# Reordering the delta-rule attention stage: gates, decays, fillers and products

### What is the reference?

```python
k, q, v = causal_conv_silu(x @ Wk), ...(x @ Wq), ...(x @ Wv)
# rotary, then k, q scaled to unit length
beta  = sigmoid(x @ bw + bb)
alpha = exp(-exp(A_log) * softplus(x @ gkw + gkb + dt_bias))
def step(S, inp):                       # S: 64 x 64 for each head
    ot = q @ S + D_param * sum(q * k) * v
    S_new = alpha * (S - beta * outer(k, k @ S)) + beta * outer(k, v)
g = x @ Wg
o = g * silu(o * rsqrt(mean(o * o) + EPS) * onorm_w)
out = o @ Wo
```

### What does the change do?

Of the gate products (x @ Wg), two more of the eight now stand ahead of the last comparison. GpSimd multiplies A's upper rows and G's lower rows with the decays, and clears G's first row; VectorE did this. VectorE's work on row scales is put in another order. Behind the query lengths TensorE waits until ten steps of the upper solve are counted and then multiplies idle data six times (the fillers). The own product of a block stands ahead of the lower and the upper products, both lower solves are put together, and turns and projections follow later; ScalarE's copies, squares and table loads are put in the order that goes with it.

```diff
--- before.py
+++ after.py
@@ -297,7 +297,7 @@
         LENGTHS = SUBS * 2 * HEADS
         first = part([P, KD, D], o_at)
 
-        GATES_BESIDE = {HC - 2: range(2), HC: range(2, HC)}
+        GATES_BESIDE = {HC - 2: range(2), HC - 1: range(2, 4), HC: range(4, HC)}
         O_STEPS = 4
         CONV_TAPS = 2 * (CONV - 1)
         PADS, CLEARED, FIRST_RAWS = 2, 4, 3
@@ -376,6 +376,15 @@
                 pool.tensor_scalar(decay[:, t, 0:t], decay[:, t - 1, 0:t], ALPHA[:, t:t + 1], None,
                                    ALU.mult).then_inc(decay_step, 1)
 
+            pool.wait_ge(decay_step, L - 1)
+            pool.wait_ge(k_step, 1)
+            own = a_rows[:, HALF:L]
+            pool.tensor_tensor(own, own, decay[:, HALF:L], ALU.mult).then_inc(decay_step, 1)
+            pool.wait_ge(k_step, 2)
+            own = g_rows[:, 1:HALF]
+            pool.tensor_tensor(own, own, decay[:, 0:HALF - 1], ALU.mult).then_inc(decay_step, 1)
+            pool.memset(g_rows[:, 0:1], 0.0).then_inc(decay_step, 1)
+
         @block.tensor
         def _(pe):
             def gate_inputs():
@@ -392,6 +401,8 @@
                     pe.wait_ge(loads.g, 16)
                     pe.wait_ge(raw_copied, FIRST_RAWS + HC - 1)
                 if c == 2:
+                    pe.wait_ge(v_acted, HC - 1)
+                if c == 4:
                     pe.wait_ge(v_acted, HC)
                 for k in range(KD):
                     mm = pe.matmul(ps[:, c // 2, (c % 2) * N:(c % 2 + 1) * N], mem.w_g[:, k, c * P:(c + 1) * P],
@@ -490,6 +501,8 @@
                                    start=(k == 0), stop=(k == KD - 1))
             mm.then_inc(ffn_summed, 1)
             lengths()
+            pe.wait_ge(solved_high, 10)
+            mem.keep_warm(pe, ps[:, E_BANK, 0:IDLE], 6)
 
             def of_tokens(s, bank, matrix, values, start, stop, heads=range(HEADS)):
 
@@ -540,21 +553,18 @@
                                        gated[s][:, c, :], start=(c == 0 and m == 0), stop=(c == HC - 1 and m == KD - 1))
                 if behind == HC:
                     mm.then_inc(out_summed, 1)
-
-
+            attend_own(0)
             solve_low(0)
-            attend_own(0)
+            solve_low(1)
             attend(0, 0)
             attend(0, 1)
-            solve_low(1)
             attend_own(1)
+            attend(1, 0)
             turn(0, 0)
-            attend(1, 0)
             turn(0, 1)
             attend(1, 1)
-            project_out(0, 0, 7)
+            project_out(0, 0, 8)
             turn(1, 0)
-            project_out(0, 7, 8)
             turn(1, 1)
             pe.wait_ge(o_added, 1)
             moe.pe_mean(pe, 0)
@@ -696,24 +706,23 @@
                 act.wait_ge(o_turned, 2 * s + half + 1)
                 act.activation(o_act[s][:, half * BANK:(half + 1) * BANK], ps[:, TURNED + 2 * s + half, :],
                                ACT.Silu, scale=vec[:, cols["onorm"]:cols["onorm"] + 1]).then_inc(o_acted, 1)
-
             keep_low(0)
             square_o(0, 0)
             square_o(0, 1)
+            keep_low(1)
             root_o(0)
             act.preload_act_table(ACT.Silu)
-            keep_low(1)
             silu_o(0, 0)
             square_o(1, 0)
             silu_o(0, 1)
+            square_o(1, 1)
             act.preload_act_table(ACT.Sqrt)
-            square_o(1, 1)
             root_o(1)
             act.preload_act_table(ACT.Silu)
             silu_o(1, 0)
             silu_o(1, 1)
+            moe.norm.square(act, 0)
             act.preload_act_table_set(LOG_AND_EXP)
-            moe.norm.square(act, 0)
             moe.norm.invert_root(act, 0)
             act.preload_act_table(ACT.Sqrt)
             moe.act_hidden(act, 0)
@@ -807,9 +816,9 @@
 
             dve.wait_ge(score_kept, HC)
             dve.transpose(a_flat, scores[:, 0:L].rearrange("p r s h -> p (r s h)")).then_inc(turned_back, 1)
-            dve.transpose(g_flat, scores[:, L:2 * L].rearrange("p r s h -> p (r s h)")).then_inc(turned_back, 1)
             dve.wait_ge(turned_back, 1)
             dve.tensor_scalar(K_LEN, diagonal(a_flat), EPS6, None, ALU.add).then_inc(k_step, 1)
+            dve.transpose(g_flat, scores[:, L:2 * L].rearrange("p r s h -> p (r s h)")).then_inc(turned_back, 1)
             dve.wait_ge(turned_back, 2)
             dve.tensor_scalar(OWN, diagonal(g_flat), vec[:, cols["Dp"]:cols["Dp"] + 1], None,
                               ALU.mult).then_inc(k_step, 1)
@@ -826,35 +835,31 @@
             dve.tensor_tensor(low_rows, low_rows, decay[:, 0:HALF], ALU.mult).then_inc(a_step, 1)
             dve.wait_ge(k_step, 3)
             dve.tensor_tensor(ROW, BETA, K_INV2, ALU.mult).then_inc(k_step, 1)
-            dve.tensor_tensor(a_rows[:, HALF:L], a_rows[:, HALF:L], decay[:, HALF:L], ALU.mult).then_inc(a_step, 1)
+            own = g_rows[:, HALF:L]
+            dve.tensor_tensor(own, own, decay[:, HALF - 1:L - 1], ALU.mult).then_inc(g_step, 1)
             dve.wait_ge(k_step, 4)
             dve.wait_ge(a_step, 1)
             own = low_rows[:, :, 0:HALF]
             dve.tensor_tensor(own, own, ROW[:, 0:HALF].unsqueeze(2).broadcast_to([P, HALF, HALF]),
                               ALU.mult).then_inc(a_step, 1)
             dve.wait_ge(a_step, 2)
+            low_product_of(0)
+            dve.wait_ge(k_rooted, 1)
+            dve.tensor_tensor(COLUMN, BETA, K_INV, ALU.mult).then_inc(k_step, 1)
+            low_subtract_of(0)
+            dve.wait_ge(k_step, 2)
+            dve.tensor_tensor(OWN, OWN, K_INV, ALU.mult).then_inc(k_step, 1)
+            low_product_of(1)
+            low_subtract_of(1)
+            low_product_of(2)
+            dve.wait_ge(decay_step, L)
             own = a_rows[:, HALF:L]
             dve.tensor_tensor(own, own, ROW[:, HALF:L].unsqueeze(2).broadcast_to([P, L - HALF, L]),
                               ALU.mult).then_inc(a_step, 1)
-            dve.wait_ge(a_step, 3)
-            low_product_of(0)
-            dve.wait_ge(k_step, 2)
-            own = g_rows[:, HALF:L]
-            dve.tensor_tensor(own, own, decay[:, HALF - 1:L - 1], ALU.mult).then_inc(g_step, 1)
-            low_subtract_of(0)
-            dve.wait_ge(k_rooted, 1)
-            dve.tensor_tensor(COLUMN, BETA, K_INV, ALU.mult).then_inc(k_step, 1)
-            low_product_of(1)
-            dve.tensor_tensor(OWN, OWN, K_INV, ALU.mult).then_inc(k_step, 1)
-            low_subtract_of(1)
-            own = g_rows[:, 1:HALF]
-            dve.tensor_tensor(own, own, decay[:, 0:HALF - 1], ALU.mult).then_inc(g_step, 1)
-            low_product_of(2)
-            dve.memset(g_rows[:, 0:1], 0.0).then_inc(g_step, 1)
             dve.wait_ge(k_step, 6)
             dve.transpose(OWN_OF_TOKEN, OWN).then_inc(own_turned, 1)
             low_subtract_of(2)
-            dve.wait_ge(g_step, 3)
+            dve.wait_ge(decay_step, L + 2)
             dve.wait_ge(kq_ready, HC)
             by_row = table.rearrange("p s h t -> p t (s h)")
             dve.transpose(by_row[:, 0:HALF], g_rows[:, 0:HALF]).then_inc(table_ready, 1)
@@ -862,7 +867,8 @@
             for k in range(3, LEAD - 1):
                 low_subtract_of(k)
                 low_product_of(k + 1)
-            dve.wait_ge(a_step, 4)
+            dve.wait_ge(a_step, 3)
+            dve.wait_ge(g_step, 1)
             for k, t in enumerate(range(L - 2, HALF - 1, -1)):
                 low = k + LEAD
                 solve_product(dve, g_rows, L, high_product, t, solved_high, k)
@@ -892,7 +898,7 @@
             own = g_rows[:, HALF:L, HALF:L]
             dve.tensor_tensor(own, own, COLUMN[:, HALF:L].unsqueeze(1).broadcast_to([P, L - HALF, L - HALF]),
                               ALU.mult).then_inc(g_step, 1)
-            dve.wait_ge(g_step, 4)
+            dve.wait_ge(g_step, 2)
             dve.transpose(by_row[:, HALF:L], g_rows[:, HALF:L]).then_inc(table_ready, 1)
 
             def of_heads(x):
@@ -930,7 +936,6 @@
                 dst = hT[:, :, s * P:(s + 1) * P]
                 dve.tensor_tensor(dst, dst, ps[:, 2 * s, 0:KD * P].rearrange("p (a b) -> p a b", a=KD),
                                   ALU.add).then_inc(o_added, 1)
-
             sum_heads(0)
             scale_heads(0)
             gate_heads(0, 0)
```

### What does the profiler show before the change?

How to read it: one execution, slowest core, us unless ns; L and a number is a source line. 1 busy time by engine, 2 the same in 40 slices (tenths; PEclk the granted TensorE clock), 3 DMA queues, 4 the chain that set the end, 5 groups by cost and what they waited for, 6 DMA issues and landing times.

```text
span 266.7 us, 6056 instructions; the slowest of 8 cores (263.4 to 266.7 us)
## 1 busy us (share of the span) xinstructions
PE 243.7 (91%) x2404; PEld 216.0 (81%) x2404; DVE 173.0 (65%) x377; ACT 160.4 (60%) x380; POOL 102.1 (38%) x119
## 2 busy tenths in 40 slices
PE   5898999999598496998999999999999999899994
PEld 3676878887487375788899999999999898789983
DVE  0002789999799964361640873246679898989972
ACT  1012585877435934665454524055599789999994
POOL 0009578820000000002440351130334999999920
PEclk9999999999869669999999999999999999999999
DMA  7999992000760000000996000000260000720001
GB/s 144 361 318 290 362 296 93 4 0 2 189 227 1 0 5 2 5 0 0 233 294 266 2 0 2 0 4 0 64 255 2 0 1 18 95 50 4 0 2 39
DMA packets 7403, 24.22 MB, mean 91 GB/s; under 512 B 896, under 2 KB 2880, under 8 KB 6608
## 3 DMA queue, kind: packets, MB, share of 16 engines
q1 hardware_dynamic: 7376, 23.85, 29.8%
HBM read 23.55 MB, written 0.29 MB: 89 GB/s over the span
## 4 chain that ended last, share of the span: by engine, by line
PE 43%; DVE 6%; ACT 1%; issue 1%; POOL 0%; ACTq 0%; DVEq 0%; POOLq 0%
PE ps_layers L1086 10%; PE ps_layers L1098 9%; PE ps_layers L1072 3%; PE ps_layers L1350 3%; PE ps_layers L1412 3%; PE ps_layers L1323 2%; DVE scratch L1665 2%; PE ps_layers L1056 2%; PE ps_layers L1434 1%; PE ps_layers L1354 1%; PE ps_layers L1410 1%; DVE ps_layers L1607 1%; PE ps_layers L136 1%; PE ps_layers L119 1%; PE ps_layers L1339 1%
## 5 line engine op out<-in xcount | busy, mean ns | idle before, releaser
L1569 ACT ACTIVATE scratch<-scratch 128x124 f32<-128x124 f32 x128 | 39.0, 393 | 3.0 <-DVE scratch L1665 2.2
L1205 POOL TENSOR_TENSOR scratch<-scratch 128x512 f32<-128x512 f32 x16 | 20.0, 1274 | 47.8 <-DVE scratch L1179 44.3
L1665 DVE TENSOR_TENSOR_SCAN scratch<-scratch,ps_layers 128x512 f32<-128x512 f32 x32 | 37.5, 1206 | 1.2 <-PE ps_layers L1410 0.5
L1729 POOL MEMSET scratch<- 128x48 f32 x1 | 0.1, 145 | 69.4 <-POOLq L279 69.4
L739 DVE SCALAR_TENSOR_TENSOR scratch<-scratch,vec 128x256 f32<-128x256 f32 x48 | 21.9, 509 | 3.8 <-ACT scratch L578 2.2
L409 PE MATMUL ps_layers<-scratch 128*128 128x256 f32 x96 | 22.5, 381 | 0.3 <-ACT scratch L606 0.3
L376 POOL TENSOR_SCALAR scratch<-scratch 128x1 f32<-128x1 f32 (+30 forms) x31 | 18.2, 588 | 7.1 <-ACT scratch L640 4.3
L409 PEld LDWEIGHTS ps_layers<-scratch 128*128 128x128 f32 x96 | 17.6, 190 | 3.3 <-ACT scratch L606 0.7
L1179 DVE SCALAR_TENSOR_TENSOR scratch<-scratch,ps_layers 128x512 f32<-128x512 f32 x16 | 10.3, 683 | 15.2 <-ACT scratch L1130 15.2
L1755 POOL TENSOR_TENSOR scratch<-scratch,w_up_early 128x512 f32<-128x512 f32 x16 | 17.3, 1091 | 7.4 <-DVE scratch L1665 7.1
L1755 POOL TENSOR_TENSOR scratch<-scratch,w_down_early 128x512 f32<-128x512 f32 (+1 forms) x16 | 16.2, 1039 | 1.2 <-DVE scratch L1665 0.5
(11 more groups left out here) (252 smaller groups left out, 568.0 us busy)
## 6 DMA issues: line engine op xcount, KB each, us to landing
scratch<-in_Wkqv SPq DMA_DIRECT2D x1, 3072.0 KB, 18.0
scratch<-in_x_and_W SPq DMA_DIRECT2D x4, 512.0 KB, 8.3
w_up_early<-in_W_up SPq DMA_DIRECT2D x4, 512.0 KB, 19.9
w_down_early<-in_W_down SPq DMA_DIRECT2D x4, 512.0 KB, 8.3
scratch<-in_W_up SPq DMA_DIRECT2D x4, 512.0 KB, 9.9
scratch<-in_W_down SPq DMA_DIRECT2D x4, 512.0 KB, 12.4
scratch<-in_Wg SPq DMA_DIRECT2D x1, 1024.0 KB, 21.1
scratch<-in_Wo SPq DMA_DIRECT2D x1, 1024.0 KB, 23.3
```

Source lines behind the costliest of these rows:

```text
L1205: pool.tensor_tensor(self.gated[s % GATED], self.gated[s % GATED], self.shares_sb[i][:, e:e + 1].broadcast_to([P, FC, P]), ALU.mult).then_ ...
L1569: a = act.activation(out[:, c, :, 1:L], self.delta[i].rearrange("p c (q l) -> p c q l", l=L)[:, c, :, 1:L], ACT.Exp, scale=self.neg_a[:, w ...
L1665: dve.tensor_tensor_scan(state, self.factor[s % FACTORS].rearrange("p a b -> p (a b)"), self.input_bank(s), 0.0, ALU.mult, ALU.add).then_i ...
```

### What were the times without the change?

| what | value |
|---|---|
| time, median of 3 runs | 267.78 us (267.71 to 283.64) |
| profiled execution, its own time | 268.54 us |
| span of its slowest core | 266.7 us (cores 263.4 to 266.7) |
| TensorE busy | 243.7 us, 91% |
| VectorE busy | 173.0 us, 65% |
| ScalarE busy | 160.4 us, 60% |
| GpSimd busy | 102.1 us, 38% |

### Did it help?

Run time went down by 0.97%.

| | before | with the change |
|---|---|---|
| time, undisturbed executions | 267.71, 267.78 us (2 of 4) | 265.08, 265.08, 265.32 us (3 of 4) |
| ratio | 1 | 0.9903, 95% interval 0.9875 to 0.9932 |
| spans of the cores, profiled execution | 263.4 to 266.7 us | 260.6 to 263.5 us |
| granted clock of the cores, mean | 0.965 to 0.974 | 0.978 to 0.987 |

The change makes the kernel 2.6 us faster, 1.0%; 6.5 us were forecast, and the time lies 0.1 us outside the range.

What follows compares the result with a forecast made beforehand. VectorE was to set the pace until about 98 us, then a TensorE, ScalarE and VectorE ladder to the normalization's mean. Gains of 3.3 and 3.2 us, 6.5 us in sum, gave 261.3 us, range 259.3 to 265.0.

Steps and rivals of the forecast that it cites:

- the first outputs: First block's attention outputs: gates, decays moved to GpSimd and a restored clock were to bring them 2.5 to 3.3 us earlier.
- The decays off VectorE: Two decays, 0.69 and 0.65 us, go to idle GpSimd; the solves then end about 1.4 us earlier.
- The clock ahead of the products: Fillers restore the near-half clock before the products, worth about 1.9 us; lower solve takes 2.0 us, not 3.64 us.
- The gates: Two gates, about 1.9 us, fill TensorE's 2.00 us idle before the last comparison; ScalarE's copies can start some 3.5 us earlier.
- The order behind the first outputs: Second block's own product, between first block's normalization and its turn, is moved ahead, freeing 3 to 4 us more.

Runs made afterwards that it cites:

- one whose products were held back: The changed kernel with 51 small matmuls of idle data in one group of 32 rows and five fillers for six; second square 33.26 us, mean 43.41 us.

### Why was the prediction wrong?

It forecast 261.3 us, a gain of 6.5 us: 3.3 us from first outputs that stand earlier, 3.2 us from the new order behind them. The time is 265.1 us, a gain of 2.6 us. All milestones here are medians over the undisturbed cores, counted from the start of the last comparison. The first outputs are done when ScalarE can square the second half of the first block's output, the "second square"; the "mean" is that of the normalization behind the attention.

**The step that failed: the first outputs.** The forecast had them 2.5 to 3.3 us earlier; the second square came 0.7 us later (30.78 against 30.05 us). With the order of the products put back and all else of the change kept it stood at 28.34 us. The sum had counted on 3.3 us, so 4.0 us are missing here. Of them 2.4 us are the new order's, which the forecast priced at nothing ahead of the first outputs. The other 1.6 us are put down to VectorE: with the old order put back TensorE waited 0.84 us for VectorE's last table, which came at 26.21 us, 0.4 us later than in the kernel before and not 1.4 us earlier.

**Main cause: the new order makes TensorE run short of instructions ahead of the first outputs.** It puts 192 small matmuls (32x32 by 64 columns) in a row, both lower solves and the first block's upper products, where before an own product (the diagonal part, large matmuls) parted them and the second lower solve came later. They execute at 2.0 us for each 64, but twice in the row stand 1.0 to 2.0 us of waiting, 64 matmuls apart. In the traces examined each wait ended 2.2 to 2.9 us after a 16 KB transfer of instructions began. The wait behind 382 or 383 matmul records (two for each matmul) from a fixed point, the end of the query lengths (with what was added ahead counted in), stands in every kernel measured, whatever matmul that is. The one behind 254 or 255 stands there too, but for one core of the kernel before, for the run with the order put back and for one whose products were held back. With 51 small matmuls added ahead both waits lay at other products, and the end stayed (mean 40.93 against 40.96 us). That the waits make up the 2.4 us is an estimate: without them both lower solves, of 2.0 us each from 21.6 us, would end at 25.6 us, ahead of VectorE's last table at 26.25 us, and the upper products' 2.0 us would end at about 28.3 us, where they end with the old order. No run took the waits away.

**The decays off VectorE: the step failed.** "The solves end about 1.4 us earlier" took GpSimd's reads as free. The tables came 0.5 us later. Of the 1.17 us of VectorE's time that two decays cost (0.60 and 0.57 us from start to start), 1.0 us went to one 128x32 product that took 1.18 us beside GpSimd's decay and 0.17 us without it; the rest, about 0.6 us by subtraction, is argued to be latency between small dependent steps, which the large products had covered. With decays and order of VectorE put back the tables were 0.5 us earlier again, and the mean 0.49 us (40.44 against 40.93 us, both with the 51 small matmuls added ahead).

**The clock ahead of the products: the 1.9 us were not there.** They were to come from a lower solve at full clock. It did run at full clock, but the upper products can't start before VectorE's last table, at 26.25 us, and with the change they started 0.3 to 1.0 us behind even that, when the first wait for instructions was over. With the fillers taken out the own product ran ahead of the solve at half clock (granted 0.50, 1.2 GHz of 2.4) and off the path, and the clock rose behind it: the solve's first 123 records took 1.94 to 2.69 us, and where they took longer the wait for instructions behind them was shorter. The fillers are worth 1.5 us all the same (mean 42.46 us without, 40.96 us with them): without them five of six cores have one more wait for instructions, of 0.69 to 1.57 us. Why it appears stays open.

**The gates: right.** They filled TensorE's idle time ahead of the last comparison, 2.00 us down to 0.26 us, and the granted clock there was 1.00 from 70 to 76 us on core 3, where it had been 0.66 from 70 to 74 us and 0.50 from 74 to 78 us. ScalarE's copies were done 3.4 us earlier (3.5 us forecast). It let the own product of the first block go first.

**The order behind the first outputs: right in size, its reason only in part.** From the second square to the mean the stretch shrank from 14.2 to 10.2 us, 4.0 us for the 3 to 4 us of the forecast; 3.4 us of it are the order's own, by the run with the order put back. The reason given was that the second block's own product is moved out from between the first block's normalization and its turn. It still stands in front of that turn; in program order it did not pass the first block's products at all. What left is the second lower solve, 64 small matmuls with a wait of 1.5 to 1.7 us among them. So the own product starts with the second square (30.67 us) and runs beside the normalization, where it had started 3.5 us behind it (33.55 against 30.05 us). The solve went ahead of the first outputs and cost the 2.4 us there, so the two are one move. At the first turn the order had gained nothing, 33.64 us with it and 33.20 us with the old one; its net gain of 1.0 us at the mean arises behind that turn. That the size came out is therefore in part luck.

The sum at the mean: 0.7 us lost ahead of the second square, 4.0 us gained behind it, 3.3 us. It reached the end: from the mean to the end of the span it was 149.9 us before and 150.1 us with the change (medians of 8 cores), and the longest spans of the two profiled executions differ by 3.2 us. The times differ by 2.6 us; the cores reach the last comparison up to 3.3 us apart from one another, which may hold the rest.

### What carries over to other kernels?

Count the instructions of a stretch as well as its time: a run of very small matmuls can end at the rate at which instructions arrive, and here neither a full clock nor a better place for the gap helped. Large matmuls between them did, with the old order; fewer instructions were not tried. Before a reorder pulls small work forward into an idle stretch, ask what must wait behind it. Work moved to an idle engine wasn't free here, as it read the same memory beside a busy one: look for a neighbour that became long.

### What did the runs show of the hardware?

- TensorE's small matmuls of fp32, 32x32 by 64 columns, take 2.0 us for 128 records when they go through the four groups of 32 rows in turn, but 2.42 us for 40 records at full clock when all lie in one group; spread over the groups the 40 took 0.76 us.
- What is read here as a wait for instructions shows in the profile as idle time with the releaser "issue". It was 1.43 to 1.98 us on all 8 cores at the same record of the program; transfers of 16 KB beside it in the windows tell it from other waits.
- At half clock the same small matmuls took 3.64 us for 128 records, and there was no such wait among them.
- A busy TensorE is no proof of a full clock. With the change it was busy from 78.56 to 82.84 us with the query lengths, and the granted clock was 0.83 in 80 to 82 us and 0.50 from 82 us on; it was half for most of the fillers, which began at 84.91 us, and full again only behind 88 us. The windows of core 3:

```profile
82.00:84.00 2.00, 0.84 (x4) 0.75 (x4) 1.83 (x11) 2.00 (x10) 0.00 (x0) 0.50 0.02 4
...
86.00:88.00 2.00, 2.00 (x6) 1.61 (x5) 1.86 (x10) 1.51 (x7) 0.00 (x0) 0.50 0.00 0
88.00:90.00 2.00, 2.00 (x8) 1.38 (x7) 1.93 (x9) 0.00 (x0) 0.00 (x0) 0.96 0.00 0
```
